# The graph stage's product as three f16 passes of split rows and split weights

### What is the reference?

```python
# layer 0: x = x + attention(relu(layernorm(x)), adj, W_Q, W_K, W_V)
# layer 1
h = jnp.maximum(_layernorm(x, axis=-1), 0.0)
mask = (adj > 0).astype(x.dtype)
for head in range(8):
    feats = h @ kernels[head]            # 4096x512 @ 512x64
    a_s = feats @ attn_self[head]
    a_n = feats @ attn_neigh[head]
    diff = a_s[:, None] - a_n[None, :]
    dense = jnp.exp(-(diff * diff)) * mask
    dense = dense / (dense.sum(axis=1, keepdims=True) + EPS)
    outs.append(dense @ feats + biases[head])
x = x + relu(concatenate(outs))
```

### What does the change do?

The graph stage multiplies in three f16 passes, low rows by high weights, high by low and high by high, in one accumulation. ScalarE writes a high f16 part of the rows beside the f32 rows, VectorE subtracts it for the low part, TensorE turns both in f16, and ScalarE and VectorE each copy one back. The weights come as two f16 parts, made in the projection stage from `wk1` scaled to a fixed top, and go through a buffer in DRAM; the scale is put back in the copy to `feats`.

```diff
 # project_rows
+    TOP_AT, SPLIT_AT = 10, 18
...
             for t in range(DT):
                 turn_weights(t)
+            sp.dma_start(wv[:, :, :], res["wk1"].rearrange("(t p) n -> p t n", p=P)).then_inc(k_loaded, 16)
             for b in range(BLOCKS):
                 turn_h(b)
+            sp.wait_ge(k_high, DT)
+            sp.wait_ge(k_low, DT)
+            sp.dma_start(res["wk1_dram"], k_parts).then_inc(k_stored, 16)
+            sp.wait_ge(k_stored, 16)
...
+            def high_wk1(t):
+                act.wait_ge(product, DT)
+                act.wait_ge(k_step, DT + 5)
+                act.activation(k_parts[:, 0, t, :], wv[:, t, :], ACT.Copy, scale=k_inverse[:, :]).then_inc(k_high, 1)
...
+            def top_of_wk1(t):
+                dve.wait_ge(k_loaded, 16)
+                dve.tensor_reduce(k_tops[:, t:t + 1], wv[:, t, :], AX.X, ALU.max, apply_absolute_value=True
+                                  ).then_inc(k_step, 1)
...
+            def low_wk1(t):
+                dve.wait_ge(k_high, t + 1)
+                dve.scalar_tensor_tensor(out=k_parts[:, 1, t, :], in0=wv[:, t, :], scalar=k_inverse[:, :],
+                                         in1=k_parts[:, 0, t, :], op0=ALU.mult, op1=ALU.subtract).then_inc(k_low, 1)
...
 # graph_rows, ScalarE
             def normalize(b):
                 if b >= 2:
-                    act.wait_ge(hT_ready, b - 1)
+                    act.wait_ge(h_low, b - 1)
                 act.wait_ge(x_loaded[b % XS], 16 * (b // XS + 1))
                 act.activation(h[:, b % 2, :], xin[:, b % XS, :], ACT.Relu, bias=shift[:, b:b + 1],
                                scale=rstd[:, b:b + 1]).then_inc(h_ready, 1)
+                if b >= 2:
+                    act.wait_ge(hT_ready, b - 1)
+                act.activation(h_rows[:, b % 2, 0, :], xin[:, b % XS, :], ACT.Relu, bias=shift[:, b:b + 1],
+                               scale=rstd[:, b:b + 1]).then_inc(h_high, 1)
...
 # graph_rows, VectorE
+            def low_part(b):
+                dve.wait_ge(h_high, b + 1)
+                dve.tensor_tensor(h_rows[:, b % 2, 1, :], h[:, b % 2, :], h_rows[:, b % 2, 0, :], ALU.subtract
+                                  ).then_inc(h_low, 1)
+
+            def copy_hT(b):
+                dve.wait_ge(hT_ready, b + 1)
+                if b >= 2:
+                    dve.wait_ge(y_ready, b - 1)
+                dve.tensor_copy(hT[:, b % 2, 1, :], psT[b % 2][1][:, :]).then_inc(hT_low, 1)
+
+            low_part(0)
+            low_part(1)
+            copy_hT(0)
             dve.wait_ge(a_loaded, 32)
             for b in range(BLOCKS + 1):
+                if b + AHEAD < BLOCKS:
+                    low_part(b + AHEAD)
+                if b + 1 < BLOCKS:
+                    copy_hT(b + 1)
                 if b < BLOCKS:
                     dve.wait_ge(feats_copied, b + 1)
...
 # graph_rows, TensorE
             def turn(b):
-                pe.wait_ge(h_ready, b + 1)
                 if b >= 2:
-                    pe.wait_ge(hT_copied, b - 1)
-                for t in range(DT):
-                    mm = pe.transpose(psT[b % 2][:, t * P:(t + 1) * P], h[:, b % 2, t * P:(t + 1) * P], ident[:, :])
+                    pe.wait_ge(hT_high, b - 1)
+                    pe.wait_ge(hT_low, b - 1)
+                for part, ready in enumerate((h_high, h_low)):
+                    pe.wait_ge(ready, b + 1)
+                    for t in range(DT):
+                        mm = pe.transpose(psT[b % 2][part][:, t * P:(t + 1) * P],
+                                          h_rows[:, b % 2, part, t * P:(t + 1) * P], ident_half[:, :])
                 mm.then_inc(hT_ready, 1)
...
-                pe.wait_ge(hT_copied, b + 1)
+                pe.wait_ge(hT_high, b + 1)
+                pe.wait_ge(hT_low, b + 1)
                 if b >= 2:
                     pe.wait_ge(feats_copied, b - 1)
-                for t in range(DT):
-                    mm = pe.matmul(psY[b % 2][:, :], hT[:, b % 2, t * P:(t + 1) * P], wk1[:, t, :],
-                                   start=(t == 0), stop=(t == DT - 1))
+                for i, (h_part, w_part) in enumerate(((1, 0), (0, 1), (0, 0))):
+                    for t in range(DT):
+                        mm = pe.matmul(psY[b % 2][:, :], hT[:, b % 2, h_part, t * P:(t + 1) * P], wk1[:, w_part, t, :],
+                                       start=(i == 0 and t == 0), stop=(i == 2 and t == DT - 1))
                 mm.then_inc(y_ready, 1)
```

### What did one profiled run look like?

The page is one execution under the profiler, slowest core; times in us unless marked ns, Lnnn a source line. Parts: engine busy times, 40 slices in busy tenths (PEclk is TensorE's granted clock), DMA queues, the critical chain, the costliest instruction groups (busy, mean ns, idle before and its releaser), DMA issues. The chain is left out here.

```text
span 3248.4 us, 47514 instructions
## 1 busy us (share of the span) xinstructions
PE 3104.3 (96%) x17964; PEld 1180.8 (36%) x17964; DVE 2016.3 (62%) x2341; ACT 1425.8 (44%) x979; POOL 1093.1 (34%) x1110
## 2 busy tenths in 40 slices
PE   6978999999999999999897999999999999999998
PEld 2433444444444444444343222222222222222222
DVE  5743333333333333333256899999999999999997
ACT  2321111111111111111245767676766677676665
POOL 3423444444444444444342222222222222222222
PEclk8988999999999999999898999999999999999999
DMA  8757777778777777776322899988888999888887
GB/s 183 194 135 164 183 184 187 184 184 187 182 183 182 184 186 181 181 184 165 105 68 75 191 190 204 199 192 194 191 194 192 199 196 201 194 193 193 192 194 151
DMA packets 485704, 578.66 MB, mean 178 GB/s; under 512 B 362352, under 2 KB 362352, under 8 KB 485552
## 3 DMA queue, kind: packets, MB, share of 16 engines
q0 software_dynamic: 106576, 377.81, 52.3%
q1 hardware_dynamic: 378976, 198.77, 26.0%
HBM read 214.70 MB, written 41.94 MB: 79 GB/s over the span
## 5 line engine op out<-in xcount | busy, mean ns | idle before, releaser
L1218 DVE SCALAR_TENSOR_TENSOR w_w<-mask_tile,w_w 128x2048 f32<-128x2048 int8 x512 | 1157.8, 2285 | 61.9 <-ACT w_w L1192 61.8
L1192 ACT ACTIVATE w_w<-w_psD,neg_unit 128x2048 f32<-128x2048 f32 x512 | 1007.4, 1968 | 416.8 <-PE w_psD L1300 353.9
L1314 PE MATMUL w_psO<-w_w,feats 128*64 128x512 f32 x4096 | 993.7, 606 | 0.0
L617 PE MATMUL a_psS<-hT_hi,a_gT 128*128 128x512 f16 x2048 | 619.8, 381 | 37.6 <-DMA a_gT<-g_dram 21.4
L1161 POOL DMA_DIRECT2D w_partial<-w_w x400 | 342.3, 856 | 812.6 <-DVE w_w L1218 599.8
L650 ACT ACTIVATE a_scores<-a_scores,a_neg_max 128x4096 f32<-128x4096 f32 x32 | 118.7, 3709 | 842.1 <-DVE a_neg_max L686 842.1
L680 DVE CUSTOM_DVE_ANT_0 a_scores<-a_psS,a_adj,a_row_scale 128x512 f32<-128x512 f32 x256 | 192.2, 751 | 403.0 <-PE a_psS L617 333.6
L581 POOL TENSOR_SCALAR a_flags<-a_strip 128x1024 int8<-128x1024 f32 x128 | 355.7, 2779 | 184.4 <-DMA a_strip<-adjT 181.6
L1314 PEld LDWEIGHTS w_psO<-w_w,feats 128*64 128x64 f32 x4096 | 248.6, 136 | 397.1 <-issue 381.7
L617 PE MATMUL a_psS<-hT_lo,a_gT 128*128 128x512 f16 x1024 | 390.1, 381 | 0.0
L628 PE MATMUL a_psU<-v_hi,a_pT_hi 128*128 128x512 f16 x1024 | 388.4, 379 | 0.0
(11 more groups left out here) (181 smaller groups left out, 2106.3 us busy)
## 6 DMA issues: line engine op xcount, KB each, us to landing
w_partial<-w_w POOLq DMA_DIRECT2D x448, 512.0 KB, 6.9
a_strip<-adjT POOLq DMA_DIRECT2D x128, 512.0 KB, 5.4
a_adj<-adj SPq DMA_DIRECT2D x128, 512.0 KB, 4.8
mask_tile<-mask_dram SPq DMA_DIRECT2D x64, 512.0 KB, 5.4
mask_dram<-a_flags POOLq DMA_DIRECT2D x128, 128.0 KB, 3.0
q_xh<-x POOLq DMA_DIRECT2D x32, 256.0 KB, 3.2
g_dram<-q_g_rows POOLq DMA_DIRECT2D x32, 256.0 KB, 4.5
a_x_in<-x POOLq DMA_DIRECT2D x32, 256.0 KB, 3.9
```

The lines of the kernel that those rows point to most:

```text
L617: mm = pe.matmul(psS[c % 2][:, :], gT[:, b.parity, g, t * P:(t + 1) * P], res[hT][:, t, c * TPC:(c + 1) * TPC, :], start=(i == 0), stop=(i ...
L1192: act.activation(w[:, slot, :, :], psD[:, :].rearrange("p (a m) -> p a m", a=GH), ACT.Exp, scale=res["neg_unit"][:, :]).then_inc(exped, 1)
L1218: dve.scalar_tensor_tensor(out=w[:, slot, :, :], in0=mask_tile[:, i % MASK_SLOTS, g % MASK_BLOCKS, :].unsqueeze(1).broadcast_to([P, GH, MC ...
L1314: mm = pe.matmul(psO[pair][F * i:F * i + F, :], feats[:, k, F * head:F * head + F], w[:, slot, 2 * pair + i, :], start=(k == 0), stop=(k = ...
```

### How fast was the old version?

| what | value |
|---|---|
| time, median of 3 runs | 3250.97 us (3248.36 to 3251.75) |
| profiled execution: its own time, its span | 3250.01 us, 3248.4 us |
| TensorE busy, share of the span | 96% |
| graph stage, first product to last `feats` copy | about 1603.7 to 1729.1 us |
| projection stage, f16 matmuls of 512 columns issued from 140 to 160 us | 95 in 20 us |
| graph stage, ScalarE, mean of one: normalize, copy of the turned rows, copy to `feats` | 804, 585, 597 ns |
| projection stage, VectorE, low part of 128x512 rows (L347), mean | 690 ns |
| distance terms, VectorE, copy of 128x1024 f16 out of PSUM (L928), median | 692 ns |
| DMA from 20 to 40 us: busy share of the engines, rate | 1.01, 174 GB/s |

### What did the forecast say?

The prediction took TensorE to bound the graph stage before, and afterwards VectorE's work with some waiting, at 3.3 us a block. Saving 18 us there and losing 4 us in the projection gave -14 us: 3237 us, range 3226 to 3248.

### Did it help?

Change in run time: -0.49%.

The changed kernel takes 3234.84 us, median of 5 runs (3231.28 to 3238.09), against 3250.97 us before (5 runs, 3248.11 to 3252.58): 16.1 us less. The ratio is 0.9951, with a 95% interval from 0.9937 to 0.9964. The profiled execution took 3231.28 us (span 3229.7 us), the lowest of the five.

What follows compares the result with a forecast made beforehand.

Steps and rivals of the forecast that it cites:

- TensorE was the limit before, at 3.87 us a block, and about 3.0 us would be its own pace after: Graph stage: TensorE, never idle at 3.87 us a block, would need 2.55 us for matmuls plus 0.43 us for transposes.
- TensorE stops being the only limit: Graph stage: VectorE's three products precede its next low part and copy, which gates TensorE's next product; 3.3 us a block.
- VectorE's work is 3.2 us a block: Graph stage: VectorE's three operations (692, 688, 678 ns) plus low part (690 ns) and f16 copy (430 ns) make 3.2 us.
- some waiting brings it to 3.3: Graph stage: because the copy gates TensorE's next product, some waiting adds up, so a block was taken as 3.3 us.
- estimated at 430 ns: Graph stage: VectorE's new f16 copy out of PSUM, estimated at 430 ns from the 692 ns for twice the size.
- ScalarE's sum of 2.9 us: Graph stage: ScalarE's work goes to about 2.9 us a block after the change.
- The load of the weights ahead of the first turn of h delays the projection by 4 us: Projection: the 1 MB load on the sync queue, about 6 us at 174 GB/s, was counted as 4 us of delay.
- -14 us: Whole kernel: the forecast change in time, -18 us from the graph stage plus 4 us paid back in the projection.
- -18: Graph stage: blocks falling from 3.87 to 3.3 us, over 32 blocks, save 18 us.
- strongest way to no gain: Graph stage: low part, transpose, copy and product don't overlap; a block takes 3.8 us, leaving only the delayed start, 3253 us.

### Why the prediction came out right, and which of its terms were off

The main cause is the shorter block of the graph stage: 3.28 us instead of 3.87, 32 times. That is 18.9 us, and from the first product of the graph stage to the first exponential two stages on the profile lost 18.5 us (151.1 to 132.6). The whole kernel went from 3250.97 to 3234.84 us.

- *TensorE was the limit before, at 3.87 us a block, and about 3.0 us would be its own pace after.* This held. When VectorE took a block's dots (its product of the features and two reductions) one block later, and GpSimd's product was held back until VectorE's was done, a block took 3.04 us, and TensorE waited for nothing between turn and product; that kernel took 3228.14 us, against 3252.62 before in the same series.
- *TensorE stops being the only limit; VectorE's copy of the turned low part stands behind its three dots and gates the next product, and a block comes to 3.3 us.* The mechanism held, and it is why the change didn't bring 3.04. The chain from that copy over the product, the copy of its features, the dots and a later block's low part to the copy two blocks on measures 6.55 us in the changed kernel's trace, 3.28 a block. Three runs bear it out. Exchanging two VectorE operations, the copy and the next low part, without changing any work made the block 3.37 us (3239.5 us in all). Taking the dots a block later, with GpSimd's product held back, made it 3.04 us, again with the same work. Leaving one of the three passes out, GpSimd's product held back as well, made it only 2.93 us (3228.26 us in all), where 2.42 would have followed if TensorE's work set the pace.
- *VectorE's work is 3.2 us a block, and some waiting brings it to 3.3.* The 3.3 came out by luck in its parts. The 3.2 adds up recorded durations; from start to start VectorE's operations fill 2.94 us of a block in the changed kernel. The waiting was taken as 0.1 us without a sum, and measured 0.32 to 0.35 us, VectorE waiting for the features. Work 0.26 us too high and waiting about 0.24 us too low cancelled.
- *VectorE's copy of 128x512 f16 out of PSUM, estimated at 430 ns.* It measured 416 ns. ScalarE's sum of 2.9 us measured 804 + 801 + 579 + 688 ns = 2.87 us. The durations of before give 2.79 us with the normalization counted twice; the copy to `feats`, which now puts the scale back, took 688 ns where it had taken 597.
- *The load of the weights ahead of the first turn of h delays the projection by 4 us.* The size stays open. With the projection's part of the change alone the kernel took 3252.7 us against 3251.65 before: about 1 us, between -1.3 and +4.6, so that 4 is high but not excluded. In that run's profile TensorE waited 6.31 us for the first turn, where it had waited 3.81; the projection's first product started 1.8 us later than before and its last one 3.5 us later. So not all of the delay lies ahead of the first product, where the forecast put it. In the changed kernel's own profile TensorE waited 3.99 us, the first product started 0.5 us earlier than before, and the last one 0.5 us later. What makes the delay differ between executions stays open, and that the load causes it is not shown.

So the forecast of -14 us came from -18 and +4, and the measured -16.1 us from about -18.5 in the stage and a remainder of 2.4 us. The profiled execution, at 3231.28 us the lowest of its five and 3.6 us below their median, doesn't show that remainder; it may be the delay in the projection, which isn't shown. The forecast's strongest way to no gain, a chain without overlap at 3.8 us a block, didn't occur: the product of one block and VectorE's and ScalarE's work for the others do overlap, and the chain that adds up closes over two blocks, through VectorE's program order.

### What carries over to other kernels?

When a change makes the engine that sets the pace faster, add up the chain of waits that closes on itself, through the buffers and through the program order of each engine, and divide it by the number of blocks that it spans: here 6.55 / 2 gave the new pace of 3.28 us, while the work of TensorE alone gave 3.04 and that of VectorE 2.94. In an engine that works in program order, put what gates the next block ahead of what only ends this one: with VectorE's dots ahead of its copy each product started 0.22 us later than it could, and the dots a block later, which looked better, cost more until GpSimd's product was held back. After such a move look at the durations again, not only at the waits: two engines that met in a harmless order can meet in a harmful one.

### What did the runs show of the hardware that had not been expected?

VectorE's product of two SBUF tensors (128x512 f32) took 0.69 us in the changed kernel, where it and GpSimd's product were released together and VectorE started 0.04 to 0.05 us earlier. It took 1.43 us, shown as a longer operation and not as a wait, when GpSimd's product had started before it. Other operations weren't stretched beside GpSimd's product: the reductions took 0.69 and 0.68 us beside it in the changed kernel, and the copy out of PSUM 0.42 us beside it in the run with the dots a block later. In that run a block took 3.04 us before the collision set in and 3.59 us with it. One wait on GpSimd, until VectorE's product was done, removed it: the kernel went from 3243.8 us (3251.65 before) to 3228.14 us (3252.62 before).

The Trainium skill, "SBUF — State Buffer", section "Who interferes with whom", states that issue order decides who blocks. The runs agree. Held back until VectorE's product was done, GpSimd's product was recorded at 1.27 us. Released together with it, VectorE first, GpSimd's took 1.78 us and VectorE's 0.69. With GpSimd's under way VectorE's took 1.43 us. GpSimd's own took 1.59 us there; it had started 0.23 us after VectorE's low part, which also reads two SBUF tensors and kept its 0.68 us.
